# Rotary attention on one core: the weighted sums of two key steps back to back, and a fourth buffer of probabilities

## The chip, the cores and the metric

One core of one Trainium2 chip runs the whole kernel. The metric is the device time of one execution in microseconds (us), the median of several runs. TensorE is called PE here (its weight loads PEld), VectorE DVE, ScalarE ACT, GpSimd POOL and SyncE SP, as the profile does.

## What is computed

A block of four layers on x of 4 batches x 1024 tokens x 128 channels, all in float32: rotary attention with 16 heads of 8 channels, a feed-forward layer, attention with a position bias, and the feed-forward layer again, each on a layer norm and added to x. Only the first touches the change:

```python
q, k, v = (qkv[0], qkv[1], qkv[2])
q = _apply_rope(q, cos, sin)
k = _apply_rope(k, cos, sin)
att = jnp.einsum('bhqd,bhkd->bhqk', q, k) * scale
att = jnp.where(causal[None, None], att, -jnp.inf)
att = jax.nn.softmax(att, axis=-1)
out = jnp.einsum('bhqk,bhkd->bhqd', att, v)
```

## The kernel before

`rope_attention` (from L534) works through 16 units (`UNITS`), each of 4 heads of one batch. The engines run programs of their own and meet at semaphores, so the order of the work is what is written out for each engine; there is no scheduler.

Each unit needs two passes over its scores. The **first pass** takes row maxima: `scores1` (L785) makes 36 tiles a unit (`TILES`), each up to 512 columns of scores in one of three PSUM banks (`ps1`, `RING`), by products of L794; 8 of the 36 lie on the diagonal and begin with a product that adds a mask (L792). DVE takes the maximum of each tile (L734, `banks`) and frees the bank: before tile n PE waits for the reduction of tile n - 3. When the 36 are through, DVE joins them (L740), POOL splits the result in three bf16 parts (L636 to L642), PE transposes them (L846), ACT writes them out negated (L710), and a DMA puts them into the rows of `stack`, so that the second pass gets scores less their maximum.

The **second pass** goes in 12 steps (`SECOND_PASS`, `STEPS`), each one block of 128 keys against up to 512 queries, transposed: steps 0 to 3 for the first half of the queries (512, 384, 256 and 128 columns), steps 4 to 11 for the second (512 columns five times, then 384, 256 and 128). In a step PE makes scores for 4 heads (`scores2`, L816) into a ring of four banks, ACT takes their exponentials (L696) into a buffer of probabilities `pt`, POOL zeroes what lies above the diagonal (L618, in steps 0 to 3 and 8 to 11), and PE sums the values with them (`weighted`, L832): for each head a product of 9 columns of values and ones (8 channels and the sum of the probabilities) in float32, the 4 heads beside each other on the array, all added up in one bank `psO`. A product in float32 is shown as two matmuls, so a sum has 8 matmuls in the trace. Sums 0 to 3 give the first half, sums 4 to 11 the second; after each half ACT copies `psO` out (L679, `o_evac`), PE transposes it (L840), ACT copies it again (L673, `o_back`), DVE takes the reciprocal of the sums (L745) and POOL normalises (L649).

PE's order ties the two passes: in a step (`IN_A_STEP`, L466) a score product of the second pass alternates with a place for tiles of the first pass, four and four, and at the end stands the weighted sum of the step before. The tiles are those of a later unit: steps 0 to 6 take tiles 16 to 35 of the next unit, steps 7 to 11 tiles 0 to 15 of the one after it. `PLACES` says how many stand at which place: 2, 4, 2, 2, 4, 4 and 2 in steps 0 to 6, and 4, 4, 4, 2 and 2 in steps 7 to 11. So the last two units lack tiles at their ends: unit 14 has none from step 7 on, unit 15 none at all.

```python
IN_A_STEP = (0, "place", 1, "place", 2, "place", 3, "place", "product")
```

Of the kernel before, what the change touches and what calls it, by code (L numbers as in the profile page):

```python
# [20 lines left out]
P = 128  # L21
B, T, D = 4, 1024, 128
NT = B * T // P
CH = 512
# [17 lines left out]
G4 = 4  # L42
# [491 lines left out]
def rope_attention(nc, g, block, f):  # L534
# [4 lines left out]
    with ExitStack() as c:  # L539
# [1 line left out]
        sem = lambda name: g.ctx.enter_context(nc.semaphore(name))  # L541
        stack, vu, mx, m_all, mmax, mrest, mrow, oT, o_raw, rden = (
            g.stack, g.vu, g.mx, g.m_all, g.mmax, g.mrest, g.mrow, g.oT, g.o_raw, g.rden)
        pt = [sb(f"probs{i}", [P, G4, CH]) for i in range(3)]

        st_loaded = g.st_loaded
        p1_done, p1_max = sem("p1_done"), sem("p1_max")
# [61 lines left out]
        @block.gpsimd  # L609
        def _(pool):  # L610
            def zero_above(u, first, last=False):

                for n, s in enumerate(DIAG_STEPS):
                    off = SECOND_PASS[s][2]
                    for x in range(2):
                        wait_alone(pool, exp_done, u * (G4 * STEPS) + (G4 * s + 2 * x + 2), g.seen_pool)
                        block_ = pt[s % 3][:, 2 * x:2 * x + 2, off:off + P]
                        pool.affine_select(out=block_, in_=block_, compare_op=ALU.is_ge, fill=0.0, base=0,  # L618
                                           pattern=[[0, 2], [1, P]], channel_multiplier=-1).then_inc(diag_zeroed, 1)
                    if n == 3 and not first:  # L620
                        normalise(u - 1, u * 2 - 1, 1)
                        if last:
                            front_gpsimd(pool, g, f, False)
                    if n == 3 and not last:
                        split_max(u + 1)
                    if n == 5:
                        normalise(u, u * 2, 0)

            def split_max(u):

                wait_alone(pool, joined, u + 1, g.seen_pool)
                m = m_all[:, :].rearrange("x (p n) -> x p n", p=2)
                rest = mrest[:, :].rearrange("x (p n) -> x p n", p=2)
                if u > 0:
                    pool.wait_ge(m_T, u)
                pool.tensor_copy(mmax[:, :, 0, :], m).then_inc(mmax1, 1)  # L636
                pool.wait_ge(mmax1, u + 1)
                pool.tensor_tensor(rest, m, mmax[:, :, 0, :], ALU.subtract).then_inc(mrest1, 1)
                pool.wait_ge(mrest1, u + 1)
                pool.tensor_copy(mmax[:, :, 1, :], rest).then_inc(mmax2, 1)  # L640
                pool.wait_ge(mmax2, u + 1)
                pool.tensor_tensor(mmax[:, :, 2, :], rest, mmax[:, :, 1, :], ALU.subtract).then_inc(mmax3, 1)  # L642

            def normalise(u, n, qc):

                wait_alone(pool, o_rden, n + 1, g.seen_pool)
                first = (u // 4) * (NQ * D) + (u % 4) * (G4 * HD_A) + qc * (TPC * D)
                out = g.O[:, ds(first, TPC * D)].rearrange("p (t c) -> p t c", t=TPC)[:, :, 0:G4 * HD_A]
                pool.tensor_tensor(out.rearrange("p t (j d) -> p t j d", j=G4), o_raw[:, :, :, 0:HD_A],  # L649
                                   rden[:, :, :].unsqueeze(3).broadcast_to([P, TPC, G4, HD_A]), ALU.mult).then_inc(o_norm, 1)  # L650

            split_max(0)
            zero_above(0, True)
            for u in range(1, UNITS - 1):
                zero_above(u, False)
            pool.wait_ge(v_unit, UNITS)
            pool.wait_ge(g.later_loaded, 48)
            zero_above(UNITS - 1, False, True)
            normalise(UNITS - 1, 2 * UNITS - 1, 1)

        @block.scalar
        def _(act):
            def values(u, i):
                if not (isinstance(u, int) and u < 3):

                    act.wait_ge(pv_done, u * STEPS - (2 * STEPS - 1))
                act.copy(vu[i][:, :, :, :].rearrange("p t j w -> p (t j w)"), g.V[:, ds(u * VU, VU)]).then_inc(v_unit, 1)

            def o_back(n):
                act.wait_ge(o_T, n + 1)  # L670
                if not (isinstance(n, int) and n == 0):
                    act.wait_ge(o_norm, n)
                act.copy(o_raw[:, :, :, :], (ring("out", n) if n < 2 * UNITS - 1 else psS[0]).rearrange("p (t j w) -> p t j w", t=TPC, j=G4)[:, :, :, 0:VW]).then_inc(o_in, 1)  # L673

            def o_evac(n, pv):
                act.wait_ge(pv_done, pv)
                if not (isinstance(n, int) and n == 0):
                    act.wait_ge(o_T, n)
                act.copy(oT[:, :], psO).then_inc(o_out, 1)  # L679

            def half(u, i, first, ahead):

                if ahead:
                    values(u + 1, (i + 1) % 3)
                for s, (qc, kt, off) in enumerate(SECOND_PASS):
                    if s == 2 and not first:
                        o_back(u * 2 - 1)
                    if s == TPC + 2:
                        o_back(u * 2)
                    if ahead and s == MAX_T + 1:  # L690
                        max_row(u + 1)
                    for h in range(G4):
                        act.wait_ge(s2_done, u * (G4 * STEPS) + (G4 * s + h + 1))
                        if h == 0 and not (first and s < 3):
                            act.wait_ge(pv_done, u * STEPS + (s - 2))
                        act.activation(pt[s % 3][:, h, off:CH], ring("scores", u * (G4 * STEPS) + G4 * s + h)[:, off:CH], ACT.Exp,  # L696
                                       scale=float(HD_A) ** -0.5).then_inc(exp_done, 1)
                    if s == 0 and not first:
                        o_evac(u * 2 - 1, u * STEPS)
                    if s == TPC:  # L700
                        o_evac(u * 2, u * STEPS + TPC)
                    if not ahead and s == 4:
                        front_scalar_att(act, f)
                    if not ahead and s == 10:
                        front_scalar_normal(act, f)

            def max_row(u):
                act.wait_ge(m_T, u + 1)
                act.wait_ge(m_loaded, 32 * u)
                act.mul(mrow[:, :], ring("max", u)[0:3 * G4 * NQ, 0:P // 2].bitcast(BF16), -1.0).then_inc(m_row, 1)  # L710

            act.wait_ge(g.v_in_place, NC)
            act.copy(vu[0][:, :, :, :].rearrange("p t j w -> p (t j w)"), g.V[:, 0:VU]).then_inc(v_unit, 1)
            act.wait_ge(g.split_done, NC)
            max_row(0)
            half(0, 0, True, True)
            for u in range(1, UNITS - 3):
                half(u, u % 3, False, True)
            half(UNITS - 3, (UNITS - 3) % 3, False, True)
            half(UNITS - 2, (UNITS - 2) % 3, False, True)  # L720
            half(UNITS - 1, (UNITS - 1) % 3, False, False)
            o_evac(2 * UNITS - 1, UNITS * STEPS)
            o_back(2 * UNITS - 1)
# [56 lines left out]
        def _(pe):  # L780
# [38 lines left out]
            def weighted(u, i, s, first):  # L819
# [9 lines left out]
                if kt == 0 and not (first and s == 0):  # L829
                    pe.wait_ge(o_out, u * 2 + qc)  # L830
                for h in range(G4):
                    ins = pe.matmul(psO[32 * h:32 * h + VW, off:CH], vu[i][:, kt, h, :], pt[s % 3][:, h, off:CH],  # L832
                                    start=kt == 0, stop=kt == last)
                ins.then_inc(pv_done, 1)

# [12 lines left out]
            def half(u, i, first, ahead=True, after=True, filled=0):  # L848
                pe.wait_ge(m_loaded, 32 * (u + 1))
                for s in range(STEPS):  # L850
                    place = 0
                    for what in IN_A_STEP:
                        if isinstance(what, int):
                            scores2(u, i, s, what)
                        elif what == "product" and s > 0:
                            weighted(u, i, s - 1, first)
                        elif what == "product" and not first:
                            weighted(u - 1, (i + 2) % 3, STEPS - 1, False)
                        elif what == "place":
                            if ahead and s < LATER:  # L860
                                scores1(u + 1, (i + 1) % 3, *PLACES[s * SLOTS_1 + place])
                            elif after and s >= LATER:
                                if s == LATER and place == 0:
                                    loaded((i + 2) % 3, filled)
                                scores1(u + 2, (i + 2) % 3, *PLACES[s * SLOTS_1 + place])
                            place += 1
# [35 lines left out]
            half(UNITS - 3, (UNITS - 3) % 3, False, filled=(UNITS - 1) // 3 + 1)  # L902
            half(UNITS - 2, (UNITS - 2) % 3, False, True, False)
            half(UNITS - 1, (UNITS - 1) % 3, False, False, False)
            weighted(UNITS - 1, (UNITS - 1) % 3, STEPS - 1, False)
            pe.wait_ge(exp_done, UNITS * G4 * STEPS)
            pe.wait_ge(o_in, 2 * UNITS - 1)
            o_transposed(2 * UNITS - 1, psS[0])
# [1001 lines left out]
```

## Time and profile before

| what | value |
|---|---|
| median of 3 runs | 1830.61 us (1828.97 to 1830.89) |
| profiled execution | 1829.18 us, span 1827.4 us |
| mean granted clock of PE over the span | 0.983 of full speed |
| PE busy | 1737.2 us (95% of the span) |
| DVE busy | 1235.7 us (68%) |
| ACT busy | 1112.9 us (61%) |
| POOL busy | 612.8 us (34%) |
| rotary attention, from the first score product of unit 0 to that of unit 15 | about 113 to 501 us |

Busy time is the sum over the engine's instructions, where overlapping ones count once; matmuls are pipelined and their ends are modelled, so that a PE shown as busy may still wait. The span has stages with different limits; the change is in one of them, so that stage's rows are the ones to read. In a timeline the first column is the start in us from the span's beginning, the second the time that the merged group covers, then engine, line, operation, operands and count; square brackets hold the idle time of the engine ahead of the group and what ended it.

### The profile page before, as it was taken

Reading aid. Unit: us, or ns where it says so; the run is one execution under the profiler, and the core shown is the slowest. Engines: PE = TensorE matmul, PEld = TensorE weight load, DVE = VectorE, ACT = ScalarE, POOL = GpSimd, SP = SyncE. Lnnn points to the kernel's source line nnn. Section 1 sums busy time; section 2 is a strip of 40 time slices with the busy share of each in tenths; the row PEclk is TensorE's granted clock in tenths of the full one; section 3 lists DMA queues with packets and bytes.
Section 4 is the critical chain, followed back from the end, with each engine's and each line's share of the span. In section 5 each row is a group of like instructions: output and inputs, shape, how many; then the busy total and the mean of one; then the engine's idle time right before and its main releaser. Section 6 shows DMA issues by size and latency. Waiting matters only on the chain. (4 is left out here: it accounts for less than half of the span.)

```text
span 1827.4 us, 35195 instructions
## 1 busy us (share of the span) xinstructions
PE 1737.2 (95%) x11897; PEld 941.2 (52%) x11897; DVE 1235.7 (68%) x3009; ACT 1112.9 (61%) x2607; POOL 612.8 (34%) x955
## 2 busy tenths in 40 slices
PE   6799999999988899999999999999999999999888
PEld 3333333333334456666666666666666666666543
DVE  6888888888637666666666666666666666666564
ACT  5448888888863366566566566566566666666422
POOL 6613332333332233333333333333333333333311
PEclk9779999999999999999999999999999999999999
DMA  4501111111101100000000000000000000000011
GB/s 126 159 2 46 42 37 39 46 45 34 31 28 43 43 11 13 24 13 13 24 13 13 24 13 13 24 13 12 25 12 13 24 13 13 24 13 13 20 41 41
DMA packets 57152, 54.62 MB, mean 30 GB/s; under 512 B 7570, under 2 KB 50354, under 8 KB 56982
## 3 DMA queue, kind: packets, MB, share of 16 engines
q1 hardware_dynamic: 56566, 51.18, 9.7%
q8 instruction: 97, 1.59, 0.4%
q10 hardware_dynamic: 416, 1.25, 0.2%
q14 instruction: 73, 0.60, 0.1%
HBM read 36.84 MB, written 11.56 MB: 26 GB/s over the span
## 5 line engine op out<-in xcount | busy, mean ns | idle before, releaser
L1542 POOL TENSOR_SCALAR room<-room,b_rden 128x256 f32<-128x256 f32 (+7 forms) x512 | 374.9, 745 | 721.4 <-DVE b_rden L1630 721.4
L1576 ACT ACTIVATE room<-room,b_neg_max 128x256 f32<-128x256 f32 (+7 forms) x512 | 393.9, 772 | 246.9 <-DVE b_neg_max L1623 246.9
L1623 DVE CUSTOM_DVE_ANT_0 room<-ps,band 128x256 f32<-128x256 f32 (+7 forms) x512 | 359.9, 754 | 151.3 <-PE ps L1731 106.0
L734 DVE TENSOR_REDUCE row_max<-ps 128x1 f32<-128x512 f32 (+2 forms) x576 | 357.5, 683 | 48.0 <-PE ps L794 45.6
L696 ACT ACTIVATE probs<-ps 128x512 f32<-128x512 f32 (+3 forms) x768 | 317.1, 508 | 54.3 <-PE ps L816 46.5
L1740 PE MATMUL ps<-identf,room 128*128 128x128 f32 x2304 | 316.1, 280 | 11.4 <-ACT pair_qk L1566 1.8
L1740 PEld LDWEIGHTS ps<-identf,room 128*128 128x128 f32 x2304 | 252.8, 141 | 108.8 <-issue 56.5
L1731 PE MATMUL ps<-pair_qk 64*128 64x512 f32 (+3 forms) x1536 | 292.6, 506 | 2.8 <-DVE b_neg_max L1623 2.8
L1640 DVE COPY probsT<-ps 128x256 f32<-128x256 f32 (+2 forms) x256 | 137.0, 540 | 106.1 <-PE ps L1740 106.1
L794 PE MATMUL ps<-stack 64*128 64x128 bf16 (+2 forms) x1280 | 179.0, 274 | 8.3 <-issue 6.8
L1731 PEld LDWEIGHTS ps<-pair_qk 64*128 64x128 f32 x1536 | 130.2, 187 | 100.9 <-issue 87.6
L816 PE MATMUL ps<-stack 64*128 64x512 bf16 (+3 forms) x768 | 171.0, 329 | 2.6 <-ACT probs L696 0.6
L832 PE MATMUL ps<-probs,v_unit 128*9 128x512 f32 (+3 forms) x1536 | 159.9, 488 | 4.2 <-POOL probs L618 2.5
L618 POOL TENSOR_SCALAR_AFFINE_SELECT probs<-probs 128x256 f32<-128x256 f32 x256 | 103.9, 406 | 173.6 <-ACT probs L696 167.6
L1709 PE MATMUL ps<-x_normT,w_pair 128*128 128x512 f32 x256 | 140.4, 632 | 0.0
L1640 DVE COPY room<-ps 128x384 f32<-128x384 f32 (+1 forms) x128 | 79.8, 624 | 69.1 <-PE ps L1740 69.1
L1587 ACT COPY probsT<-ps 128x384 f32<-128x384 f32 x192 | 95.1, 495 | 51.0 <-PE ps L1740 47.1
L816 PEld LDWEIGHTS ps<-stack 64*128 64x128 bf16 x768 | 55.5, 94 | 109.3 <-ACT probs L696 85.9
L794 PEld LDWEIGHTS ps<-stack 64*128 64x128 bf16 x1280 | 73.4, 96 | 65.0 <-issue 38.7
L1576 ACT ACTIVATION_READ_ACCUMULATOR room<-room,b_neg_max 128x1 f32 x512 | 97.3, 190 | 0.0
L1566 ACT ACTIVATE pair_qk<-ps 128x512 f32<-128x512 f32 x64 | 37.5, 586 | 94.4 <-PE ps L1709 94.4
L1768 PE MATMUL ps<-probsT,room 128*64 128x256 f32 (+1 forms) x768 | 85.0, 364 | 0.6 <-DVE room L1646 0.6
(181 smaller groups left out, 1932.6 us busy)
## 6 DMA issues: line engine op xcount, KB each, us to landing
band<-bias_rows_dram SPq DMA_DIRECT2D x64, 128.0 KB, 2.1
stack<-qk_parts_dram SPq DMA_DIRECT2D x64, 96.0 KB
qk_parts_dram<-room SPq DMA_DIRECT2D x6, 768.0 KB, 4.7
stack<-qk_parts_dram SPq DMA_DIRECT2D x64, 64.0 KB
bias_rows_dram<-bias_rows_once_dram SPq DMA_DIRECT2D x16, 192.0 KB, 3.7
w_pair<-L_attn_b_Wq SPq DMA_DIRECT2D x33, 64.0 KB, 1.9
w_pair<-L_attn_b_Wk SPq DMA_DIRECT2D x33, 64.0 KB, 2.0
w_pair<-L_attn_b_Wv SPq DMA_DIRECT2D x33, 64.0 KB, 1.9
```

Of the source, the lines that this page charges most:

```text
L696: act.activation(pt[s % 3][:, h, off:CH], ring("scores", u * (G4 * STEPS) + G4 * s + h)[:, off:CH], ACT.Exp, scale=float(HD_A) ** -0.5).th ...
L734: dve.reduce_max(dst, src, AX.X).then_inc(p1_max, 1)
L794: ins = pe.matmul(ps1[n % RING][:, col * P:(col + w) * P], q_side(i, h)[:, qt * P:(qt + 1) * P], k_side(i, h)[:, k0 * P:(k0 + w) * P], sta ...
L816: pe.matmul(ring("scores", n)[:, off:CH], k_side(i, h)[:, kt * P:(kt + 1) * P], q_side(i, h)[:, qc * CH + off:(qc + 1) * CH], start=True, ...
L832: ins = pe.matmul(psO[32 * h:32 * h + VW, off:CH], vu[i][:, kt, h, :], pt[s % 3][:, h, off:CH], start=kt == 0, stop=kt == last)
L1542: pool.tensor_scalar(p, p, rden[:, slot, k, h:h + 1], 1.0, ALU.mult, ALU.mult).then_inc(norm_done, 1)
L1576: act.activation(p, p, ACT.Exp, bias=mneg[:, slot, k, h:h + 1], scale=-1.0, accum_out=den[:, slot, k, h:h + 1]).then_inc(exp_done, 1)
L1623: dve.tensor_tensor_reduce(out=sc[slot][:, h, lo:lo + w], in0=psS[h][:, lo:lo + w], in1=band[par][:, h, T - w:T], scale=1.0, scalar=-LOW, ...
L1640: dve.tensor_copy(dst, src[:, 0:len(blocks) * P].rearrange("p (h n q) -> p h n q", h=h1 - h0 + 1, q=P)).then_inc(dve_out, 1)
L1709: ins = pe.matmul(dst, w3[:, k // 2, :], x, start=True, stop=True)
L1731: ins = pe.matmul(psS[h][:, at + lo:at + hi], qk[par][rows, 0, qt * P:(qt + 1) * P], qk[par][rows, 1, lo:hi], start=True, stop=True)
L1740: ins = pe.transpose(dst[:, n * P:(n + 1) * P], sc[slot][:, h, lo + b * P:lo + (b + 1) * P], g.identf[:, :])
```

## The change

The weighted sums no longer stand one at the end of each step. At the end of every even step PE makes the sums of the two steps before it, one right behind the other; odd steps have none. At step 0 these are the sums 10 and 11 of the unit before, and behind the last unit both are made at the end. The probabilities of four steps are kept instead of three, and ACT's exponential of step s waits for the sum of step s - 4. What is computed stays the same, and so do the sizes of all instructions.

```diff
--- before.py
+++ after.py
@@ -541,7 +541,7 @@
         sem = lambda name: g.ctx.enter_context(nc.semaphore(name))
         stack, vu, mx, m_all, mmax, mrest, mrow, oT, o_raw, rden = (
             g.stack, g.vu, g.mx, g.m_all, g.mmax, g.mrest, g.mrow, g.oT, g.o_raw, g.rden)
-        pt = [sb(f"probs{i}", [P, G4, CH]) for i in range(3)]
+        pt = [sb(f"probs{i}", [P, G4, CH]) for i in range(4)]
 
         st_loaded = g.st_loaded
         p1_done, p1_max = sem("p1_done"), sem("p1_max")
@@ -614,7 +614,7 @@
                     off = SECOND_PASS[s][2]
                     for x in range(2):
                         wait_alone(pool, exp_done, u * (G4 * STEPS) + (G4 * s + 2 * x + 2), g.seen_pool)
-                        block_ = pt[s % 3][:, 2 * x:2 * x + 2, off:off + P]
+                        block_ = pt[s % 4][:, 2 * x:2 * x + 2, off:off + P]
                         pool.affine_select(out=block_, in_=block_, compare_op=ALU.is_ge, fill=0.0, base=0,
                                            pattern=[[0, 2], [1, P]], channel_multiplier=-1).then_inc(diag_zeroed, 1)
                     if n == 3 and not first:
@@ -691,9 +691,9 @@
                         max_row(u + 1)
                     for h in range(G4):
                         act.wait_ge(s2_done, u * (G4 * STEPS) + (G4 * s + h + 1))
-                        if h == 0 and not (first and s < 3):
-                            act.wait_ge(pv_done, u * STEPS + (s - 2))
-                        act.activation(pt[s % 3][:, h, off:CH], ring("scores", u * (G4 * STEPS) + G4 * s + h)[:, off:CH], ACT.Exp,
+                        if h == 0 and not (first and s < 4):
+                            act.wait_ge(pv_done, u * STEPS + (s - 3))
+                        act.activation(pt[s % 4][:, h, off:CH], ring("scores", u * (G4 * STEPS) + G4 * s + h)[:, off:CH], ACT.Exp,
                                        scale=float(HD_A) ** -0.5).then_inc(exp_done, 1)
                     if s == 0 and not first:
                         o_evac(u * 2 - 1, u * STEPS)
@@ -829,7 +829,7 @@
                 if kt == 0 and not (first and s == 0):
                     pe.wait_ge(o_out, u * 2 + qc)
                 for h in range(G4):
-                    ins = pe.matmul(psO[32 * h:32 * h + VW, off:CH], vu[i][:, kt, h, :], pt[s % 3][:, h, off:CH],
+                    ins = pe.matmul(psO[32 * h:32 * h + VW, off:CH], vu[i][:, kt, h, :], pt[s % 4][:, h, off:CH],
                                     start=kt == 0, stop=kt == last)
                 ins.then_inc(pv_done, 1)
 
@@ -852,10 +852,12 @@
                     for what in IN_A_STEP:
                         if isinstance(what, int):
                             scores2(u, i, s, what)
-                        elif what == "product" and s > 0:
-                            weighted(u, i, s - 1, first)
-                        elif what == "product" and not first:
-                            weighted(u - 1, (i + 2) % 3, STEPS - 1, False)
+                        elif what == "product" and s % 2 == 0:
+                            for back in (2, 1):
+                                if s > 0:
+                                    weighted(u, i, s - back, first)
+                                elif not first:
+                                    weighted(u - 1, (i + 2) % 3, STEPS - back, False)
                         elif what == "place":
                             if ahead and s < LATER:
                                 scores1(u + 1, (i + 1) % 3, *PLACES[s * SLOTS_1 + place])
@@ -902,7 +904,8 @@
             half(UNITS - 3, (UNITS - 3) % 3, False, filled=(UNITS - 1) // 3 + 1)
             half(UNITS - 2, (UNITS - 2) % 3, False, True, False)
             half(UNITS - 1, (UNITS - 1) % 3, False, False, False)
-            weighted(UNITS - 1, (UNITS - 1) % 3, STEPS - 1, False)
+            for back in (2, 1):
+                weighted(UNITS - 1, (UNITS - 1) % 3, STEPS - back, False)
             pe.wait_ge(exp_done, UNITS * G4 * STEPS)
             pe.wait_ge(o_in, 2 * UNITS - 1)
             o_transposed(2 * UNITS - 1, psS[0])
```

What moves on PE, at the end of a steady unit's steps 7 and 8 (`ps<-stack` at L816 are scores of the second pass, at L794 tiles of the first, at L792 a tile's mask; L832 is a weighted sum, with the number of its buffer of probabilities; L846 transposes the maxima). Before, from the sum that ends step 7 to the end of step 8:

```order
L832 MATMUL ps<-probs0,v_unit2 9x512 x4
L816 MATMUL ps<-stack2 128x512
L794 MATMUL ps<-stack1 128x256 x2
L816 MATMUL ps<-stack2 128x512
L794 MATMUL ps<-stack1 128x128 x4
L816 MATMUL ps<-stack2 128x512
L792 MATMUL ps<-mask_query_key,identb 128x512
L794 MATMUL ps<-stack1 128x128 x4
L816 MATMUL ps<-stack2 128x512
L794 MATMUL ps<-stack1 128x256 x2
L832 MATMUL ps<-probs1,v_unit2 9x512 x4
L846 MATMUL ps<-identb,max_parts 96x128
```

The change, step 8 from its first score product:

```order
L816 MATMUL ps<-stack2 128x512
L794 MATMUL ps<-stack1 128x256 x2
L816 MATMUL ps<-stack2 128x512
L794 MATMUL ps<-stack1 128x128 x4
L816 MATMUL ps<-stack2 128x512
L792 MATMUL ps<-mask_query_key,identb 128x512
L794 MATMUL ps<-stack1 128x128 x4
L816 MATMUL ps<-stack2 128x512
L794 MATMUL ps<-stack1 128x256 x2
L832 MATMUL ps<-probs2,v_unit2 9x512 x4
L832 MATMUL ps<-probs3,v_unit2 9x512 x4
L846 MATMUL ps<-identb,max_parts 96x128
```

The sum that stood ahead of step 8 now stands behind it, beside the next one; between step 7 and step 8 scores and tiles follow each other with nothing between.

The same on PE around step 10, whose sums have 512 and 384 columns. Before, from the sum at the end of step 9 into step 11:

```order
L832 MATMUL ps<-probs2,v_unit2 9x512 x4
L816 MATMUL ps<-stack2 128x256 x3
L794 MATMUL ps<-stack1 128x256 x2
L816 MATMUL ps<-stack2 128x256
L794 MATMUL ps<-stack1 128x256 x2
L832 MATMUL ps<-probs0,v_unit2 9x384 x4
L816 MATMUL ps<-stack2 128x128 x3
L792 MATMUL ps<-mask_query_key,identb 128x512
L794 MATMUL ps<-stack1 128x128 x4
```

The change, from the first scores of step 10 into step 11:

```order
L816 MATMUL ps<-stack2 128x256 x3
L794 MATMUL ps<-stack1 128x256 x2
L816 MATMUL ps<-stack2 128x256
L794 MATMUL ps<-stack1 128x256 x2
L832 MATMUL ps<-probs0,v_unit2 9x512 x4
L832 MATMUL ps<-probs1,v_unit2 9x384 x4
L816 MATMUL ps<-stack2 128x128 x3
L792 MATMUL ps<-mask_query_key,identb 128x512
L794 MATMUL ps<-stack1 128x128 x4
```

Here too the sum ahead of the step's scores has moved behind its tiles, and the tile with a mask in step 11 is the first to follow the pair. On DVE, POOL and SP the order of the instructions is the same; on ACT only the waits of the exponentials differ.

## Rows read from the trace of the kernel before

**Rows 1.** Windows of a full unit and the last: us, busy of each engine, clock, DMA.

```profile
295.30:321.30 26.00, 25.59 (x245) 9.24 (x241) 22.96 (x40) 21.73 (x55) 8.15 (x22) 1.00 0.13 41
...
501.30:525.50 24.20, 21.38 (x172) 6.88 (x168) 3.64 (x16) 21.29 (x54) 9.11 (x20) 1.00 0.10 30
```

**Rows 2.** Waits, 113 to 503 us: who waited for whom, sum, times, longest.

```profile
DVE row_max L734 <- PE ps L794: 41.5, 87, 0.6
...
PEld ps L792 <- DVE row_max L734: 26.7, 59, 0.6
...
PEld ps L794 <- DVE row_max L734: 8.1, 17, 0.6
...
PEld ps L816 <- ACT o_raw L673: 3.1, 14, 0.2
```

**Rows 3.** Timeline of DVE over one unit, 295.3 to 322 us.

```profile
300.44 1.29 DVE L734 TENSOR_REDUCE row_max<-ps 128x1 f32<-128x512 f32 x2 [0.63 <-PE ps L794]
301.64 0.24 DVE L745 RECIPROCAL rden<-o_raw 128x16 f32<-128x16 f32 x1
302.39 6.07 DVE L734 TENSOR_REDUCE row_max<-ps 128x4 f32<-128x512 f32 x10 [0.50 <-PE ps L794]
309.07 1.29 DVE L734 TENSOR_REDUCE row_max<-ps 128x1 f32<-128x512 f32 x2 [0.61 <-PE ps L794]
310.39 0.38 DVE L740 TENSOR_REDUCE row_max_joined<-row_max 128x32 f32<-128x128 f32 x1
310.90 0.69 DVE L734 TENSOR_REDUCE row_max<-ps 128x4 f32<-128x512 f32 x1
...
311.66 4.26 DVE L734 TENSOR_REDUCE row_max<-ps 128x4 f32<-128x512 f32 x7
316.17 2.48 DVE L734 TENSOR_REDUCE row_max<-ps 128x2 f32<-128x512 f32 x4 [0.24 <-PE ps L794]
319.08 1.29 DVE L734 TENSOR_REDUCE row_max<-ps 128x2 f32<-128x512 f32 x2 [0.43 <-PE ps L794]
320.81 1.29 DVE L734 TENSOR_REDUCE row_max<-ps 128x4 f32<-128x512 f32 x2 [0.44 <-PE ps L794]
```

**Rows 4.** Timeline of PE in steps 7 to 11 of the same unit, three windows.

```profile
311.66 0.38 PE L794 MATMUL ps<-stack 64*128 64x128 bf16 x4
311.97 1.04 PE L832 MATMUL ps<-probs,v_unit 128*9 128x512 f32 x8
...
312.41 0.61 PE L832 MATMUL ps<-probs,v_unit 128*9 128x512 f32 x4
312.95 0.39 PE L816 MATMUL ps<-stack 64*128 64x512 bf16 x1
...
314.30 0.27 PE L794 MATMUL ps<-stack 64*128 64x256 bf16 x1
314.57 1.04 PE L832 MATMUL ps<-probs,v_unit 128*9 128x512 f32 x8
315.55 0.26 PE L846 MATMUL ps<-identb,max_parts 128*96 128x128 bf16 x1
315.74 0.33 PE L816 MATMUL ps<-stack 64*128 64x384 bf16 x1
...
316.92 0.39 PE L792 MATMUL ps<-mask_query_key,identb 128*128 128x512 bf16 x1 [0.24 <-DVE row_max L734]
...
317.56 1.05 PE L832 MATMUL ps<-probs,v_unit 128*9 128x512 f32 x8
318.54 0.39 PE L816 MATMUL ps<-stack 64*128 64x256 bf16 x3
...
319.08 0.83 PE L832 MATMUL ps<-probs,v_unit 128*9 128x384 f32 x8
319.85 0.28 PE L816 MATMUL ps<-stack 64*128 64x128 bf16 x3
```

**Rows 5.** Timeline of PE's weight loads, 303.5 to 304 and 311.6 to 313.1 us.

```profile
303.73 0.09 PEld L794 LDWEIGHTS ps<-stack 64*128 64x128 bf16 x1 [0.49 <-DVE row_max L734]
...
311.97 0.12 PEld L832 LDWEIGHTS ps<-probs,v_unit 128*9 128x9 f32 x8
```

## The prediction

> **What bounds it now.** The change lies in the rotary attention: sixteen units of twelve steps, 26 us each while row maxima are still to be taken. The windows come first: in the unit from 295.3 us PE is busy 25.59 of 26.0 us, VectorE 22.96 and ScalarE 21.73, at a granted clock of 1.00 [rows 1]. That looks like PE alone. The waits say more: VectorE's reduction of the row maxima waits for PE's first-pass products (41.5 us in 87 waits), and PE's weight loads wait for that reduction (26.7 and 8.1 us) [rows 2]. The two take turns, through a ring of three banks. Third, VectorE's rows over one unit: it works in packed stretches with six pauses of 0.63, 0.50, 0.61, 0.24, 0.43 and 0.44 us, 2.85 in sum, each put down to PE [rows 3]; that nearly fills the 3.04 us that its 22.96 leave of 26.0. Since its work is fixed, **a unit is as long as VectorE's 23 us plus its pauses**. Last, PE's rows in the same steps show what makes a pause [rows 4].
>
> *How a pause arises.* A tile is let in when the reduction three tiles back is done: the weight load at 303.73 [rows 5] comes 0.06 us after the end of the second reduction of the stretch that starts at 302.39 (ten in 6.07 us are 0.60 apart and 0.68 long, so the second ends at 303.67 [rows 3]). At that moment VectorE has two tiles waiting and a third coming, 3 x 0.60 - 0.06 = **1.74 us of work**. If PE takes longer until the first tile of the next step reaches VectorE, the difference is a pause. Two checks on the trace [rows 3, 4]:
> - Step 8 to 9: the last tile's second product starts at 314.30, its first about 0.12 before, at 314.18; the weighted sum at 314.57 (+0.39); the transpose of the maxima at 315.55 (+0.98); step 9's scores at 315.74 (+0.19); the next reduction at 316.17 (+0.43). Sum 1.99, less 1.74: 0.25. The row says 0.24.
> - Step 9 to 10: mask product of the last tile 316.92, sum 317.56 (+0.64), scores 318.54 (+0.98), reduction 319.08 (+0.54): 2.16 less 1.74 is 0.42. The row says 0.43.
>
> Where one sum of 0.98 us stands alone at a step's end (311.97 to 312.95 [rows 4]), there is no pause: one sum of 512 columns is just what three banks cover.
>
> **The change, part by part.**
>
> *Removed: half of the switches.* A weighted sum of 512 columns holds PE for 0.98 us until the next product (311.97 to 312.95), one of 384 for 0.77 (319.08 to 319.85). So 128 columns take 0.21, and 0.98 - 4 x 0.215 = 0.12 is the way out. The way in: four 128-column products start from 311.66, 0.055 apart, so the last is through at 311.88, and the sum starts at 311.97: 0.09 [rows 4]. Of two sums in one go one way in and one way out fall away: 0.21 us a pair, 6 pairs a unit, 1.26 us of PE. This is the gain, if PE's time is what counts.
>
> *Moved: the earlier sum of each pair goes one step later, to the end of the even step.* The odd step then has tiles without a sum, the even step two sums. The pairs: 512 + 512 columns, 0.86 + 0.98 = 1.84 us (after steps 6 and 8); 512 + 384, 0.86 + 0.77 = 1.63 (after steps 2 and 10); 256 + 128, 0.43 + 0.34 = 0.77 (after steps 0 and 4). In the odd step and on into the even one PE has only scores and tiles, makes them faster than VectorE takes them, and waits for the ring; at the pair VectorE again has 1.74 us of work at most, and PE stays away longer. By the rule checked above:
> - after step 8: the last tile has two products of 256 columns, 2 x 0.11, and the way in 0.09, so 0.31; then 1.84, 0.19 and 0.43: 2.77, less 1.74: a pause of **1.03** (was 0.24)
> - after step 10: 0.31, the pair 1.63, and step 11 up to its first reduction 0.96 (319.85 to 320.81): 2.90, less 1.74: **1.16** (the two pauses there were 0.43 and 0.44)
> - after step 2: a tile of 512 columns 0.22, a score product of 256 0.11, way in 0.09; 1.63; 0.96: 3.01, less 1.74 and the reciprocal's 0.24: **1.03** (were 0.63 and 0.50)
> - after step 6: the last score product there waits for ScalarE's copy o_raw, already now 0.22 us each time (3.1 us in 14 waits [rows 2]), so between tile and sum lie 0.31 + 0.22 = 0.53, or twice that wait, 0.75, as the copy hangs on the sums after step 4, which end late (next point); I take 0.75; then 1.84 and 0.43: 3.02, less 1.74 and the joined maximum's 0.5 (310.39 to 310.90 [rows 3]): **0.78** (was 0.61)
> - after steps 0 and 4: 0.31 + 0.77 + 0.43 = 1.51, under 1.74: no pause; but PE starts the next step some 0.4 us late, and the tile with a mask there comes late by a part of its two switches: **0.2** in both together, an estimate from the 0.21 of one way in and out.
>
> *What stays.* ScalarE waits at step s for the sum of step s - 4 where it was s - 3: for even s the same place in PE's order, for odd s one step earlier. The copies of the sums to SBUF wait for sums 3 and 11, which stay at the ends of steps 4 and 0. GpSimd's masks get a step more for every even step. No DMA and no other queue is moved past. So these cost nothing, and PE's lateness covers them. The clock: PE waits more, but in the last unit it is busy 21.38 of 24.2 us and the clock still stands at 1.00 [rows 1], so nothing is charged.
>
> *Sum.* The pauses after steps 2 and 6 come in 15 units, those after 8 and 10 in 14, since the last two units have no tiles left to take ahead; the 0.2 is split between them. 15 x (1.03 + 0.78 + 0.1 - 0.63 - 0.50 - 0.61) = 15 x 0.17 = 2.6. 14 x (1.03 + 1.16 + 0.1 - 0.24 - 0.43 - 0.44) = 14 x 1.18 = 16.5. In the last two units 8 pairs without tiles gain at most 8 x 0.21 = 1.7; ScalarE is busy 21.29 of 24.2 us there, so I take half, -0.8. In all +18.3. The profiled execution took 1829.2 us (span 1827.4), 1.4 below the median of the runs: 1829.2 + 18.3 is 1847.5, with some of the 1.4 **1848 us**.
>
> **Rivals.**
> - *PE's time counts (faster).* If the pauses grew no longer, 1.26 us would go in each of some 15.5 units: -19.5, 1810 us. For it: PE 98% busy. Against: the two checks, which leave a second sum no room under 1.74 us. It decides from a ring of five banks, since 2.77 us are 4.6 reductions of 0.60. Chance 0.11. The Trainium skill speaks for this rival (TensorEngine Tiling (Array Packing), Key Properties: a change of the tiling mode drains TensorE); the ways in and out in [rows 4] agree with it.
> - *The two cancel.* If PE took score products past a tile that waits, the pair would follow the last tile at once: up to 0.3 us off the four long pauses, 4 x 0.3 x 14.5 = 17, 1831 us. No wait in the profile shows such overtaking. 0.06.
> - *The second sum does not follow without a gap.* The eight weight loads of a sum start within 0.12 us from 311.97 [rows 5], and the second four products only at 312.41 [rows 4]: loads run under products of the same sum, so I charged nothing. If the second sum's load of 0.09 us stood open, four pauses in some 14.5 units cost 5 us more: 1853. 0.13. By the Trainium skill (TensorE: Matmul & The Clock Gate, Part 3) a load overlaps only products on other rows of the array, which would make it so; the rows within one sum do not agree.
> - *The change does not do what it says*: the later sum of a pair waits, at the end of its step, for the exponentials of the step before, as it does now, so a new wait has no place. No chance of its own.
>
> **Numbers.** My forecast 0.70 and the open load 0.13 are both slower: 0.83. Faster 0.11, within 0.2% 0.06; 0.2% is 3.7 us, about what a measurement of this kernel can tell from no change. The range: below, each of the four long pauses 0.2 shorter than worked out, 4 x 0.2 x 14.5 = 12 us: 1836; above, the open load's 5 and 0.15 more in each of the four legs from tile to sum, 9: 1862. It leaves out the two cases that are not slower, and 2 in 10 with a little of the rest.
>
> **What would show it.** Right: a unit of about 27.2 us; VectorE's pauses four long ones of 0.8 to 1.2 us, after steps 2, 6, 8 and 10, where there were six short ones; more idle time of PE's loads behind the row maxima; sums of two steps that start 0.86 us apart. Wrong: a unit under 26 us, or pauses that stay below 0.7; then the three banks are not the limit. If the second sum starts later than 0.9 us after the first, the load was open.

## The result and the profile after

The changed kernel takes 1855.78 us (median of 4 runs, 1852.08 to 1856.79) against 1830.34: a ratio of 1.0136 (95% interval 1.0124 to 1.0148), 25 us slower. The forecast was 1848 us in a range of 1836 to 1862. The profiled execution took 1856.3 us, its span 1854.5 us, 27.1 longer than before.

A unit (from one unit's first score product to the next one's) took 25.99 us, (477.29 - 139.37) / 13; now it takes (500.04 - 141.55) / 13 = 27.58. Where the 27.1 us lie, from the same starts: -1.1 before unit 0, +3.3 in unit 0, +20.6 in units 1 to 13 (1.58 each), +1.7 in unit 14, +2.5 from unit 15 to the last sum, +0.2 behind it (27.2 by the rounded terms).

The window of a unit shows PE, VectorE, ScalarE and GpSimd as busy as before, to 0.14 us; the same work is spread out [rows 1]:

```profile
307.00:334.60 27.60, 25.45 (x244) 10.09 (x243) 22.86 (x39) 21.72 (x55) 8.15 (x22) 1.00 0.14 39
```

The waits over 113 to 530 us, of DVE and of PE's weight loads [rows 2]: both directions of the turn-taking have grown. VectorE's longest wait, 3.0 us, stands in unit 0, under the lower clock; over 140 to 500 us its longest is 1.2, where it was 0.6.

```profile
DVE row_max L734 <- PE ps L794: 65.2, 58, 3.0
...
PEld ps L794 <- DVE row_max L734: 49.8, 103, 0.8
...
PEld ps L792 <- DVE row_max L734: 31.8, 73, 0.6
```

DVE over one unit, the same view as [rows 3]:

```profile
307.13 6.37 DVE L734 TENSOR_REDUCE row_max<-ps 128x4 f32<-128x512 f32 x10 [1.17 <-PE ps L794]
...
314.80 7.50 DVE L734 TENSOR_REDUCE row_max<-ps 128x4 f32<-128x512 f32 x12 [1.14 <-PE ps L794]
322.34 0.38 DVE L740 TENSOR_REDUCE row_max_joined<-row_max 128x32 f32<-128x128 f32 x1
323.79 0.69 DVE L734 TENSOR_REDUCE row_max<-ps 128x4 f32<-128x512 f32 x1 [1.07 <-PE ps L794]
...
324.56 4.26 DVE L734 TENSOR_REDUCE row_max<-ps 128x4 f32<-128x512 f32 x7
329.85 3.68 DVE L734 TENSOR_REDUCE row_max<-ps 128x2 f32<-128x512 f32 x6 [1.04 <-PE ps L794]
334.71 0.69 DVE L734 TENSOR_REDUCE row_max<-ps 128x4 f32<-128x512 f32 x1 [1.18 <-PE ps L794]
```

Six pauses of 2.85 us in sum have become four of 1.14, 1.07, 1.04 and 1.18 (the 1.17 in the first row closes the unit before): 4.43 us. The growth, 1.58, is the growth of the unit. That the two agree is arithmetic, since a unit is VectorE's fixed work plus its pauses, as it is for any engine; it does not show that VectorE holds the unit up.

PE around the pair after step 8 [rows 4], and its weight loads there [rows 5]:

```profile
327.08 0.39 PE L794 MATMUL ps<-stack 64*128 64x256 bf16 x2
327.40 1.91 PE L832 MATMUL ps<-probs,v_unit 128*9 128x512 f32 x16
329.23 0.26 PE L846 MATMUL ps<-identb,max_parts 128*96 128x128 bf16 x1
329.42 0.33 PE L816 MATMUL ps<-stack 64*128 64x384 bf16 x1
```

```profile
325.28 0.11 PEld L794 LDWEIGHTS ps<-stack 64*128 64x128 bf16 x2 [0.46 <-DVE row_max L734]
...
325.88 0.22 PEld L794 LDWEIGHTS ps<-stack 64*128 64x128 bf16 x4 [0.38 <-DVE row_max L734]
...
326.48 0.10 PEld L792 LDWEIGHTS ps<-mask_query_key,identb 128*128 128x128 bf16 x1 [0.32 <-DVE row_max L734]
...
327.40 0.12 PEld L832 LDWEIGHTS ps<-probs,v_unit 128*9 128x9 f32 x8 [0.21 <-ACT probs L696]
327.83 0.11 PEld L832 LDWEIGHTS ps<-probs,v_unit 128*9 128x9 f32 x4 [0.32 <-issue]
328.26 0.11 PEld L832 LDWEIGHTS ps<-probs,v_unit 128*9 128x9 f32 x4 [0.32 <-issue]
```

Here is VectorE's part of the mechanism. In step 8 PE's loads wait three times for a reduction. Then the pair takes 1.83 us (327.40 to 329.23), and from the last tile (327.08) to the next reduction (329.85) lie 2.77 us, the sum that was forecast. The loads of the second sum run under the products of the first (327.83, 328.26) and none stands open: the forecast's 0.86 + 0.98 is 1.84.

What the forecast did not have is ScalarE. Its timeline in the same unit, the pauses of over half a microsecond and one full stretch:

```profile
314.09 3.29 ACT L696 ACTIVATE probs<-ps 128x128 f32<-128x128 f32 x8 [1.03 <-PE ps L816]
318.30 0.59 ACT L679 COPY oT<-ps 128x512 f32<-128x512 f32 x1 [0.91 <-PE ps L832]
318.78 2.08 ACT L696 ACTIVATE probs<-ps 128x512 f32<-128x512 f32 x4
...
323.66 4.38 ACT L696 ACTIVATE probs<-ps 128x512 f32<-128x512 f32 x8 [0.66 <-PE ps L816]
329.53 0.27 ACT L710 ACTIVATE max_rows<-ps 96x128 bf16<-96x128 bf16 x1 [1.48 <-PE ps L846]
...
334.00 1.04 ACT L696 ACTIVATE probs<-ps 128x128 f32<-128x128 f32 x4 [1.32 <-PE ps L816]
```

In the kernel before, ScalarE had seven pauses of over 0.2 us in the unit from 295.3 us, 3.70 us in sum; three were over half a microsecond:

```profile
303.32 2.06 ACT L696 ACTIVATE probs<-ps 128x512 f32<-128x512 f32 x4 [0.60 <-PE ps L816]
...
308.72 0.28 ACT L673 COPY o_raw<-ps 128x144 f32<-128x144 f32 x1 [0.71 <-PE ps L840]
...
318.86 2.29 ACT L696 ACTIVATE probs<-ps 128x256 f32<-128x256 f32 x8 [1.11 <-PE ps L816]
```

Now it has five, 5.40 in sum: a growth of 1.70, about what VectorE's pauses grew by. It runs dry at the long pairs too: its ring has four banks, and four exponentials of 512 columns are 2.1 us of work from the first start to the last end (318.78), about 1.9 if the last one's overlap with its successor is left out; hardly more than VectorE's 1.74. So after the result there were two theories: the reductions alone, or both rings.

### The profile page after: what moved, and what is told of

Read it like the earlier page. It is cut to its first block and busy times, and to the rows that moved or that the text cites. A ratio compares the mean times of both kernels' runs of the same rounds, so it can differ in the third digit from the quotient of the medians.

```text
span 1854.5 us, 35134 instructions
## 1 busy us (share of the span) xinstructions
PE 1736.4 (94%) x11837; PEld 954.6 (51%) x11897; DVE 1234.4 (67%) x3009; ACT 1115.2 (60%) x2607; POOL 614.7 (33%) x955
## 5 line engine op out<-in xcount | busy, mean ns | idle before, releaser
L696 ACT ACTIVATE probs<-ps 128x512 f32<-128x512 f32 (+3 forms) x768 | 325.6, 519 | 68.3 <-PE ps L816 61.2
L794 PE MATMUL ps<-stack 64*128 64x128 bf16 (+2 forms) x1280 | 186.6, 275 | 40.4 <-DVE row_max L734 22.8
L816 PE MATMUL ps<-stack 64*128 64x512 bf16 (+3 forms) x768 | 183.6, 330 | 3.5 <-ACT probs L696 2.0
L832 PE MATMUL ps<-probs,v_unit 128*9 128x512 f32 (+3 forms) x1536 | 145.1, 495 | 0.9 <-POOL probs L618 0.9
L794 PEld LDWEIGHTS ps<-stack 64*128 64x128 bf16 x1280 | 73.4, 97 | 103.5 <-DVE row_max L734 61.2
L816 PEld LDWEIGHTS ps<-stack 64*128 64x128 bf16 x768 | 59.4, 94 | 71.1 <-ACT probs L696 33.2
```

What stands on the lines that cost most here:

```text
L696: act.activation(pt[s % 4][:, h, off:CH], ring("scores", u * (G4 * STEPS) + G4 * s + h)[:, off:CH], ACT.Exp, scale=float(HD_A) ** -0.5).th ...
L794: ins = pe.matmul(ps1[n % RING][:, col * P:(col + w) * P], q_side(i, h)[:, qt * P:(qt + 1) * P], k_side(i, h)[:, k0 * P:(k0 + w) * P], sta ...
L816: pe.matmul(ring("scores", n)[:, off:CH], k_side(i, h)[:, kt * P:(kt + 1) * P], q_side(i, h)[:, qc * CH + off:(qc + 1) * CH], start=True, ...
```

## The experiments

Unit times below are worked out like the two above, from the first score products of units 1 and 14.

**The two sums apart.** In the even step the earlier sum goes to the step's middle:

```diff
-IN_A_STEP = (0, "place", 1, "place", 2, "place", 3, "place", "product")
+IN_A_STEP = (0, "place", 1, "place", "earlier", 2, "place", 3, "place", "product")
...
```

> The same four buffers and the same steps as in the change, but the two sums of an even step stand apart: the earlier one in the middle of the step, behind the second place for tiles, the later one at its end. My theory (PE stays away from the first-pass tiles for longer than three banks of row maxima last, 1.74 us): no stretch without tiles is then longer than one sum, so the long pauses of 1.04 to 1.18 us go and the time is near that of the kernel before, 1826 to 1838 us. Rival (the delay of the sums, or the fourth buffer, costs by itself): it stays at 1850 to 1860 us.

Measured: 1853.47 us, ratio 1.0132 (1.0115 to 1.0149), 27.62 us a unit. My expectation missed: the number is the rival's, that the delay of the sums or the fourth buffer costs by itself. (The buffer is tried alone further down. The delay also stands in the change under "Both light", where all of it costs 0.16 us a unit.) VectorE's rows show what was wrong with my expectation:

```profile
314.02 7.28 DVE L734 TENSOR_REDUCE row_max<-ps 128x4 f32<-128x512 f32 x12 [1.34 <-PE ps L794]
...
322.73 0.69 DVE L734 TENSOR_REDUCE row_max<-ps 128x4 f32<-128x512 f32 x1 [1.01 <-PE ps L794]
...
327.19 1.29 DVE L734 TENSOR_REDUCE row_max<-ps 128x4 f32<-128x512 f32 x2 [0.64 <-PE ps L794]
328.90 2.48 DVE L734 TENSOR_REDUCE row_max<-ps 128x2 f32<-128x512 f32 x4 [0.41 <-PE ps L794]
```

After steps 2 and 6 (1.34 and 1.01) the tiles stand in the first two places only, so no tile came between the two sums: the stretch without tiles was as long as in the change. Where tiles do come between, around step 8, one pause of 1.04 has become two, 0.64 and 0.41. The first is the rule's again: the tile behind the earlier sum begins with a mask, so that from the last tile before the sum (324.82) to the next reduction (327.19) lie 2.37 us, and 2.37 less 1.74 is 0.63. The experiment did not tell the theories apart, since it shifted the stretches without shortening their sum.

**A bank from one ring to the other.**

```diff
-RING = 3
-RING_2 = 4
+RING = 4
+RING_2 = 3
...
-        psS = [bank(7), bank(0), bank(1), bank(2)]
-        ps1 = [bank(RING + n) for n in range(RING)]
+        psS = [bank(0), bank(1), bank(2)]
+        ps1 = [bank(3), bank(4), bank(5), bank(7)]
...
```

> The change with one PSUM bank moved from the ring of second-pass scores (4 to 3) to that of first-pass tiles (3 to 4). My theory: VectorE has 4 x 0.60 - 0.06 = 2.34 us of work at a pair, each long pause is 0.6 us shorter (about 0.5 us), a unit takes 25.0 to 26.5 us instead of 27.6 and the whole 1815 to 1842 us, less gain if ScalarE now lacks its fourth bank. Rival (the pair starves ScalarE, whose ring of scores is the limit): with three banks of scores it gets slower than the change, over 1860 us.

Measured: 1861.9 us, ratio 1.018 (1.0163 to 1.0197), 27.66 us a unit. My expectation missed, and the total is the rival's number; but most of what it adds to the change does not lie at the pairs. A unit with tiles is only 0.09 us longer than in the change. In the profiled executions unit 14 took 26.93 us instead of 25.71, and from unit 15 to the last sum it was 32.21 instead of 27.58, part of that at a lower clock (0.64 in 533 to 536 us).

In the units with tiles the fourth bank shortened only one of VectorE's long pauses, the one after step 8, from 1.04 to 0.71; the other three are 1.30, 1.19 and 1.29. ScalarE's pauses, now with three banks, have grown at three of five places, most of all after step 6, from 0.66 to 1.16, and from 5.40 to 5.87 in sum:

```profile
313.34 3.05 ACT L696 ACTIVATE probs<-ps 128x128 f32<-128x128 f32 x8 [1.32 <-PE ps L816]
...
322.81 4.13 ACT L696 ACTIVATE probs<-ps 128x512 f32<-128x512 f32 x8 [1.16 <-PE ps L816]
```

PE's loads for the scores wait more for the exponentials than in the change. First the change, over 113 to 530 us, then this version, over 140 to 500:

```profile
PEld ps L816 <- ACT probs L696: 26.9, 73, 1.0
```

```profile
PEld ps L816 <- ACT probs L696: 70.6, 195, 0.9
```

So the ring of scores has no bank to give. A bank moved the other way was not tried.

**VectorE light, before and change.** The edit, in both:

```diff
-                    dve.reduce_max(dst, src, AX.X).then_inc(p1_max, 1)
+                    dve.reduce_max(dst, src[:, :, 0:w * P // 2], AX.X).then_inc(p1_max, 1)
```

> The kernel before, with row maxima taken over the first half of each block's columns only (the maxima are then partial; all products, exponentials and sums stay). It takes VectorE's rate out of the stage: a reduction is worked out at about 0.33 us instead of 0.60. My theory: VectorE no longer limits, a unit falls to 23 to 25.5 us, held by PE and ScalarE (21.7 us busy), the whole 1785 to 1822 us. Rival (ScalarE's ring or the sums themselves limit): little changes, 1822 to 1830 us.

> The change with the same half row maxima as in e6_light_before. My theory: without VectorE's limit the pairs show the switches they save, so it is no slower than e6_light_before, by 0 to 19 us faster (at most 1.26 us a unit). Rival (the pair costs by itself, in ScalarE's ring, in the clock or on PE): it stays slower than e6_light_before by 15 us or more.

Measured: the kernel before 1809.6 us (ratio 0.989, 0.9873 to 0.9906; 25.16 us a unit), the change 1825.43 us (ratio 0.9978, 0.9968 to 0.9987; 26.02 us a unit). So VectorE's rate does bound both, as halving the columns of its reductions gains 20 and 30 us; but the change stays 15.8 us behind, as the rival said. My theory of VectorE alone fell here. VectorE's pauses did not go: its ring now holds less work, and in the light change they are up to 2.2 us long. But VectorE is busy only 14.1 of 26.0 us there and has time to spare:

```profile
296.17 1.75 DVE L734 TENSOR_REDUCE row_max<-ps 128x4 f32<-128x256 f32 x5 [2.19 <-PE ps L794]
```

ScalarE, whose work is unchanged, still pauses at the pairs in the light change, 4.5 us a unit:

```profile
295.46 3.05 ACT L696 ACTIVATE probs<-ps 128x128 f32<-128x128 f32 x8 [1.03 <-PE ps L816]
299.07 0.58 ACT L679 COPY oT<-ps 128x512 f32<-128x512 f32 x1 [0.55 <-PE ps L832]
...
304.43 4.14 ACT L696 ACTIVATE probs<-ps 128x512 f32<-128x512 f32 x8 [0.66 <-PE ps L816]
309.65 0.27 ACT L710 ACTIVATE max_rows<-ps 96x128 bf16<-96x128 bf16 x1 [1.09 <-PE ps L846]
...
313.82 1.04 ACT L696 ACTIVATE probs<-ps 128x128 f32<-128x128 f32 x4 [1.16 <-PE ps L816]
```

**Both light.** The new theory: a pair outlasts both rings. With the edit above and, from unit 1 on, half the columns of each exponential:

```diff
-                        act.activation(pt[s % 3][:, h, off:CH], ...
+                        upto = CH if first else off + (CH - off) // 2
+                        act.activation(pt[s % 3][:, h, off:upto], ...
```

> The kernel before with half row maxima as in e6_light_before, and from unit 1 on exponentials over the first half of each step's columns only (the probabilities of the other half are old ones). Both engines that empty PE's rings are then fast. New theory (a pair outlasts both rings, VectorE's three banks and ScalarE's four): PE alone limits, a unit takes 24.0 to 25.1 us, the whole 1790 to 1809 us. It is the base for e11.

> The change with both engines made light as in e10_both_light_before. New theory: with neither ring a limit the saved switches come through, up to 1.26 us a unit: 5 to 19 us faster than e10_both_light_before. Rival (the pair costs on PE itself, by an open weight load, or by the clock): no faster or slower than it.

Measured: 1796.89 us (24.64 us a unit) and 1800.88 us (24.80). The change's loss per unit goes from 1.58 over 0.86 to 0.16 us as the two consumers are made fast, one after the other: nine tenths of it comes through these two consumers. But the second half of the theory missed, and the number is the rival's: the change is still 4 us slower, and the saved switches do not come through even here. PE's weight loads wait longer for the reductions than in the light kernel before, though these now take 0.42 us. The waits of the light kernel before, over 140 to 450 us:

```profile
PEld ps L793 <- DVE row_max L735: 13.7, 38, 0.4
```

and of the light change:

```profile
PEld ps L795 <- DVE row_max L735: 18.5, 51, 0.5
...
PEld ps L793 <- DVE row_max L735: 12.6, 38, 0.4
```

One reading is that in the odd steps, with no sum between the tiles, PE comes round to the third bank before a tile's way through product, reduction and semaphore is over. It was not tried on its own, and the waits alone do not show it: in the same views the loads' waits of the scores for ScalarE fell from 45.5 to 6.8 us.

**Which pairs.** Only the pairs of steps 0 and 4 (256 + 128 columns), and only the other four:

```diff
-                        elif what == "product" and s % 2 == 0:
-                            for back in (2, 1):
+                        elif what == "product":
+                            for back in (2, 1) if s in (0, 4) else () if s in (3, 11) else (1,):
```

```diff
-                        elif what == "product" and s % 2 == 0:
-                            for back in (2, 1):
+                        elif what == "product":
+                            for back in (2, 1) if s in (2, 6, 8, 10) else (1,) if s in (0, 3, 4, 11) else ():
...
```

> Of the change only the two short pairs, 256 + 128 columns after steps 0 and 4 (0.77 us of sums); the other steps have their sum at their own end as before. New theory: a short pair lies under both rings' backlog (1.74 us of VectorE, about 1.9 us of ScalarE), so nothing is lost and at most 2 x 0.21 us a unit is won: 1823 to 1833 us. Rival (every pair and every delayed sum costs alike): a third of the change's loss, 1836 to 1842 us.

> The other part of the change: only the four long pairs, after steps 2, 6, 8 and 10. New theory: they carry the whole loss, 1848 to 1860 us. Rival (every pair costs alike): two thirds of it, 1844 to 1848 us.

Measured: short pairs 1831.95 us, ratio 1.0019 (1.001 to 1.0028), 26.25 us a unit; long pairs 1854.04 us, ratio 1.0134 (1.0118 to 1.0149), 27.52 us a unit. The long ones carry 1.53 of the 1.58 us. The time of the short ones is inside the forecast, but on its wrong side: they gain nothing and lose 0.26 us a unit. The two parts make 1.79 and not 1.58, so they do not simply add.

**The fourth buffer alone.**

```diff
-        pt = [sb(f"probs{i}", [P, G4, CH]) for i in range(3)]
+        pt = [sb(f"probs{i}", [P, G4, CH]) for i in range(4)]
```

> Of the change only the fourth buffer of probabilities and the later wait of the exponentials; every step keeps its own sum. All theories but one: no change, 1826 to 1833 us. Rival (the buffers' place or number costs by itself): a part of the change's 25 us shows here.

Measured: 1828.55 us, ratio 0.9998 (0.9989 to 1.0007), 25.98 us a unit. The buffer and the later wait cost nothing that these runs can tell, which is about 0.1%.

**No pairs where no tiles are left.**

```diff
-                        elif what == "product" and s % 2 == 0:
-                            for back in (2, 1):
+                        elif what == "product":
+                            pairs = after or (ahead and s < LATER)
+                            for back in ((2, 1) if s % 2 == 0 else ()) if pairs else (1,):
...
```

> The change, but with one sum at each step's end where no tiles are left: unit 14 from step 7 on and unit 15. Theory (there the pairs lose through ScalarE's ring, and PE's rests let its clock fall to half at the pair of the last unit's step 2): about 3 us less than the change, 1850 to 1854 us, and the clock stays at 1.00 in the last unit. Rival (the pairs gain there, as I put it in the sum): 1856 to 1858 us.

Measured: 1853.44 us, ratio 1.0134 (1.0119 to 1.015), whose interval does not part it from the change's 1.0136. The profiled executions differ more: unit 14 takes 24.98 us instead of 25.71, and from unit 15 to the last sum it is 25.08 instead of 27.58, 25.08 also in the kernel before. The windows of this stretch, first in the change, then without the pairs, with the clock third from the end:

```profile
525.70:553.30 27.60, 23.25 (x181) 8.09 (x184) 3.63 (x16) 21.86 (x57) 10.18 (x22) 0.94 0.08 28
```

```profile
523.20:549.00 25.80, 22.00 (x180) 7.02 (x176) 3.64 (x16) 21.73 (x55) 9.86 (x22) 1.00 0.09 30
```

In the profiled execution of the change the clock was at its lower level, 1.2 GHz, during the pair of step 2: PE was busy 1.29 of 2 us, in the next 2 us the clock fell (0.82 on average), in the 2 us after that it stood at 0.50, and the pair took 3.05 us (530.79 to 533.84) where the same one takes 1.62 in another unit (312.21 to 313.83).

```profile
527.00:529.00 2.00, 1.29 (x16) 0.35 (x8) 0.00 (x0) 2.00 (x6) 0.82 (x2) 1.00 0.22 80
529.00:531.00 2.00, 1.75 (x12) 0.93 (x16) 0.25 (x1) 2.00 (x8) 0.82 (x2) 0.82 0.00 0
531.00:533.00 2.00, 2.00 (x12) 0.31 (x8) 0.00 (x0) 0.54 (x2) 0.82 (x2) 0.50 0.01 4
```

So 1.4 of the 2.5 us are the clock, in this execution. That the pairs made it fall is not shown. In the second version of the next experiment, which has no pairs, it also fell around step 2 of unit 15 (0.60 in 505 to 507 us, 0.55 in 507 to 509), and from unit 15 to the last sum it was 26.56 us.

**The rule turned round.** If a pause is the time without tiles, the kernel before should gain when the transposes, which stand right behind a sum, move elsewhere: first to the middle of the next step (behind its tiles, in steps 2 and 6), then between those tiles.

```diff
-                    if s == 1 and not first:
-                        ring_free("out", u * 2 - 1)
-                        o_transposed(u * 2 - 1, ring("out", u * 2 - 1))
...
+                            if place == 2 and s == 2 and not first:
+                                ring_free("out", u * 2 - 1)
+                                o_transposed(u * 2 - 1, ring("out", u * 2 - 1))
...
```

The second has `place == 1` there.

> Not part of the change: the kernel before, with the transposes of the sums (after steps 1 and 5) and of the maxima (after step 8) moved from right behind a weighted sum into the middle of the next step, and ScalarE's copies of them with it. Theory (a pause of VectorE or ScalarE comes from PE being away from its ring for longer than the ring lasts): the pauses of 0.63, 0.61 and 0.24 us shrink, up to 1.2 us a unit: 1812 to 1828 us. Rival (PE alone limits the kernel before, so moving work about does nothing): 1828 to 1833 us.

> As e12_apart, but the transposes of the sums stand between the two tiles of steps 2 and 6 (behind their first place for tiles) instead of behind both; in e12_apart VectorE's pauses after steps 1 and 5 were gone, but those after steps 2 and 6 had grown by what the transposes take, 0.59 us, since no tile follows them there. Theory (a pause is the time from the last tile to the next, less three banks): no stretch without tiles grows now, two pauses of about 0.6 us go and one of at most 0.2 us comes each time, 0.4 to 0.9 us a unit: 1814 to 1824 us. Rival (PE is as good as full at 25.8 of 25.9 us, so the pauses can't shrink further): 1824 to 1830 us.

Measured: 1828.53 us (ratio 0.9993, 0.9984 to 1.0002; 25.90 us a unit) and 1830.19 us (ratio 1.0003, 0.9994 to 1.0012; 26.01 us a unit). The pauses do move as the rule says, in the first of the two:

```profile
301.24 7.37 DVE L735 TENSOR_REDUCE row_max<-ps 128x4 f32<-128x512 f32 x12 [1.09 <-PE ps L795]
...
309.84 0.69 DVE L735 TENSOR_REDUCE row_max<-ps 128x4 f32<-128x512 f32 x1 [0.81 <-PE ps L795]
```

The 0.63 and 0.61 behind steps 1 and 5 [rows 3] are gone, and the pauses behind steps 2 and 6 have grown to 1.09 and 0.81. But their sum hardly falls, from 2.85 to 2.78 and 2.71 us, and so the unit's length hardly does. The times are the rival's, to 0.2 us; its reason, that PE alone limits, does not fit the light kernel before, which is 20 us faster with the same work on PE. No version that does all the work is clearly faster than the kernel before.

## Why the prediction was right or wrong, point by point

- *Direction and place*: right. VectorE's pauses stand at the four long pairs, and the rule sized them: forecast 1.03, 0.78, 1.03 and 1.16 us after steps 2, 6, 8 and 10, measured 1.14, 1.07, 1.04 and 1.18. The pause after step 6 was mis-sized most. From its last tile (the product starts at 320.59) to the sum (321.40) lie 0.81 us, not 0.75, and the first reduction of step 7 comes 0.55 after the scores (323.24 to 323.79), not 0.43; with these two the rule gives 0.96, so 0.11 stays unexplained. The 0.2 put at the two short pairs shows as no pause of its own here, though on their own they cost 0.26. A unit grew by 1.58 us; the forecast's two parts make 0.17 + 1.18 = 1.35.
- *The gain of 0.21 us a pair*: real as a duration (1.83 for a pair, not 2 x 0.98 and another way in), but it was not won in any version, not even with both consumers light.
- *No open load*: right, the second sum follows 0.86 us after the first (327.40 to 328.26).
- *"What stays ... nothing" for ScalarE*: incomplete. Its waits on the sums cost nothing (the fourth buffer alone: ratio 0.9998), but its own ring of scores runs dry at the pairs as VectorE's does. With VectorE light the change still lost 0.86 us a unit. That one consumer's pauses gave nearly the right time was in part luck: both rings last about equally long, 1.74 and 1.9 us, and the two consumers' pauses grew by about the same, 1.58 and 1.70. As an account of the cause it was half.
- *The last two units, -0.8*: wrong in sign. They cost 1.7 + 2.5 us in the profiled execution; in the execution without these pairs 3.2 of this was gone. With it fell *the clock, nothing charged*: I read the 1.00 of the last unit as a margin, and the fall there cost 1.4 us. What set it off is not shown.
- *Unit 0*: taken as any other unit. It grew by 3.3 us instead of about 1.4; the clock stood at its lower level there in both kernels, and rose later in this execution (0.51 still in 116.2 to 120.8 us, over the pair of step 2). In the trace of the version without the last pairs, whose unit 0 is the same program, it took 27.33 us against 29.47 here, so some 2 us of it differ between executions of the same order.

So the 8.8 us between the forecast's 18.3 and the 27.1 of the profiled executions: 3.0 in units 1 to 13 (13 x 0.23), 4.8 in the last two (4.2 instead of -0.8 and unit 14's 0.17), 2.0 in unit 0 (3.3 instead of 1.35), and -1.0 outside the stage.

What stays open: where the saved 1.26 us of PE go with both consumers light. The way of one tile through the three banks is a guess that no run tried; a larger ring was not tried there, as all eight banks are in use.

## What to carry to other kernels

Where one engine feeds others through rings, price a batch by the longest stretch in which one ring gets nothing, and compare that with (banks x time per item) of each ring, not with the share of busy time alone. Here 2.8 us stood against 1.74 and 1.9. Do it for every consumer, and then ask whether that consumer has time to spare: a pause of 2.2 us of a VectorE that was busy 14 of 26 us cost less than one of 1.1 us of a VectorE busy 23 of 26. A saved switch on the feeding engine is worth nothing while a consumer without spare time runs dry. And what looks like an interruption, one sum at the end of each step, was here the better order.

## What was not expected of the hardware

The weight loads of the second sum, on the same 128 rows as the products in flight, start four at a time as the next four products start (327.83 and 328.26) and leave no gap. By the Trainium skill (TensorE: Matmul & The Clock Gate, Part 3) loads overlap products in flight only when the row group differs; these rows, with four column groups of 9 columns, do not agree with that sentence taken alone. The same part of the Trainium skill also lets a load be pulled ahead when it goes to the background weight buffer; the rows fit this, though none shows which buffer a load went to. And one pair at the lower clock, in the last unit, cost 1.4 us more (3.05 instead of 1.62), which the mean clock of the last unit, 0.94, hardly shows.
